# A graph layer on one core: GpSimd's edge round as four gathers and then four scatters instead of two and two in turn

## The chip, the core and the metric

The kernel runs on one core of a Trainium2 chip. The engines of the core have a queue of instructions each and run side by side: TensorE (PE, with PEld for its weight loads), VectorE (DVE), ScalarE (ACT), GpSimd (POOL) and SyncE (SP), which here only starts DMAs. They wait for each other through semaphores. The metric is the time of one execution on the device in microseconds (us), median of several runs. The profile is that of one execution.

## The reference

One message-passing layer of a graph network over 50,000 nodes and 50,000 edges. A node has 160 features: 64 scalars and 32 vectors of 3. `src` and `dst` are the two ends of each edge; messages are computed from node `dst` and summed at node `src`.

```python
h = jnp.maximum(_layernorm(x, axis=-1), 0.0)
xj = h[dst]; s = xj[:, :64]; v = xj[:, 64:].reshape(e, 32, 3)
m0 = s @ Wm_ss * dist * INV8 + jnp.einsum('eui,ei->eu', v, r_vec) @ Wm_vv * (INV_SQRT3 * INV_SQRT32)
m1 = (s @ Wm_sv)[:, :, None] * r_vec[:, None, :] * INV8 + jnp.einsum('eui,uw->ewi', v, Wm_vs) * dist[:, :, None] * INV_SQRT32
m0 = m0 + s @ Lm_s * INV8
m1 = m1 + jnp.einsum('eui,uw->ewi', v, Lm_v) * INV_SQRT32
agg = jax.ops.segment_sum(jnp.concatenate([m0, m1.reshape(e, 96)], axis=-1), src, num_segments=n)
u0, u1 = ...      # products of h with agg, summed over weights Wu_ss, Wu_vv, Wu_sv, Wu_vs, plus linear terms
out = x + h + jnp.concatenate([u0, u1.reshape(n, 96)], axis=-1)
```

## The kernel before

There are two stages. `edges` computes the messages and adds them up in `agg`, a table in DRAM with a row of 160 numbers per node. `nodes` then reads `agg` and computes the update of the nodes. The second stage starts when all engines have finished the first, and the change doesn't touch it.

`edges` takes the edges in 100 rounds of 500 (`R` = 125 partitions by `SUB` = 4 groups `a`), and one tile of 500 nodes beside them in each round, whose normalized features are stored for the node stage. Every engine runs its own `body(n, v)` with rounds in flight one behind another:

- SyncE loads the indices `dst_i` of round n + 3, the node rows `xn` of n + 1 and the edge data (`src_i`, `row_i`, `at`) of n, and stores `ht` of n - 2.
- GpSimd, in its body n, **gathers** the rows `xg` of round n + 2 from `x` by `dst_i` (four indirect DMAs, one for each group `a`), and **scatters** the sums `total` of round n - 3 to `agg` by `to_i` (four indirect DMAs that add to the rows in DRAM).
- VectorE, in its body n: messages (`msg`) of n - 2 in two pairs, between them statistics of `xn` and `xg` of n (L398, L401), the index `to_i` of n - 3 from `total` (L445 to L453), and the matrix `same` of n - 1.
- ScalarE: the copy `total` of n - 3 out of PSUM (`sum_out`, L565), and of round n the scaled rows `hg` (L527, L528).
- TensorE: transposes, the products of the messages (L629 to L632) and the sums of messages with equal `src` within the 500 (L643).

Two scatters of different rounds may have a row in common, and the additions of two such DMAs in flight could get lost. So the first scatter of round n waits until all of round n - 1 have landed: `pool.wait_ge(added, n * 16 * SUB)`, since each DMA raises `added` by 16 when it has landed. Within a round the rows are distinct: the 500 edges are summed by `src` first, and only the first edge of each `src` carries the sum to the table.

`xg` has four buffers (`NX`), `total` and `to_i` have two. So `sum_out` of round n waits on `added` for the scatters of round n - 2, and the index of round n as well. A gather of round n waits on `dst_in` for its indices and on `h_ready` until ScalarE has used the rows of n - 4.

The two kinds of DMA alternate by halves: `gather(n + 2, .., half)` and `scatter(n - 3, .., half)` for half 0 and then half 1; the waits stand in half 0. Bodies 98 to 102 have no gathers left and are four scatters in a row.

GpSimd, VectorE, ScalarE, TensorE and SyncE run 8 rounds written out, then a loop with 4 rounds to a turn, and the last ones written out again.

Of the kernel before, what the change touches and what calls it, by code (L numbers as in the profile page):

```python
# [15 lines left out]
SUB = 4  # L16
# [147 lines left out]
def edges(nc, ctx, N, ET, x, x_t, src_col, src_row, dst_col, attr_t, consts, agg, hs, hv, ident, edge_w, prepared):  # L164
# [10 lines left out]
    def sem(name):  # L175
        return ctx.enter_context(nc.semaphore(name))

    NX = 4
# [38 lines left out]
    dst_in = [sem(f"dst_in{v}") for v in range(NX)]  # L217
# [10 lines left out]
    h_ready = sem("h_ready")  # L228
# [9 lines left out]
    total_ready = sem("total_ready")  # L238
    index_ready = sem("index_ready")
    added = sem("added")  # L240
# [9 lines left out]
    def is0(n):  # L250
        return isinstance(n, int) and n == 0
# [77 lines left out]
    @block.gpsimd  # L329
    def _(pool):  # L330
        def started():

            pool.sem_inc(passed, 1)

        def gather(n, v, half):
            if half == 0:
                pool.wait_ge(dst_in[v], (n - v) * (16 // NX) + 16)
                if not (isinstance(n, int) and n < NX):
                    pool.wait_ge(h_ready, n - (NX - 1))
                started()  # L340
            for a in (2 * half, 2 * half + 1):
                pool.indirect_dma_start(xg[v][:, a, :], None, x,  # L342
                                        bass.IndirectOffsetOnAxis(ap=dst_i[v][:, a:a + 1], axis=0))\
                    .then_inc(gathered[v], 16)

        def scatter(n, u, half):

            if half == 0:
                pool.wait_ge(total_ready, n + 1)
                pool.wait_ge(index_ready, n + 1)  # L350
                if is0(n):
                    table_clear(pool)
                else:
                    pool.wait_ge(added, n * 16 * SUB)
            started()
            for a in (2 * half, 2 * half + 1):
                pool.indirect_dma_start(agg, bass.IndirectOffsetOnAxis(ap=to_i[u][:, a:a + 1], axis=0),  # L357
                                        total[u][:, a, 0:D], None, compute_op=ALU.add)\
                    .then_inc(added, 16)

        for n in range(2):
            for half in range(2):
                gather(n, n, half)

        def body(n, v):
            u = v % 2
            if isinstance(n, int) and n < 2:
                clear_some(pool, n * pieces // 2, (n + 1) * pieces // 2)
            for half in range(2):
                if not (isinstance(n, int) and n + 2 >= ET):  # L370
                    gather(n + 2, (v + 2) % NX, half)
                if not (isinstance(n, int) and n < 3):
                    scatter(n - 3, 1 - u, half)

        for n in range(2 * NX):
            body(n, n % NX)
        with pool.Fori(2, ET // NX - 1) as i:
            for v in range(NX):
                body(i * NX + v, v)
        for n in range(ET - NX, ET + 3):  # L380
            body(n, n % NX)
        pool.wait_ge(added, ET * 16 * SUB)
# [899 lines left out]
```

## Time and profile before

| | |
|---|---|
| median of 3 runs | 6470.67 us (6458.12 to 6477.71) |
| the profiled execution | 6471.93 us |
| its span, first to last instruction | 6469.8 us |
| GpSimd busy in the span | 5720.5 us (88%) |
| VectorE busy | 5806.0 us (90%) |
| TensorE matmuls busy | 5850.4 us (90%) |
| ScalarE busy | 2683.3 us (41%) |
| mean granted clock of TensorE | 0.97 |

The time of the runs is a little longer than the span, since it includes what lies around the first and the last instruction. The shares are averages over two stages that have different limits, so they say little here: what bounds a stage is to be read from the stage alone, in time and by what each engine waits for. In the views, "issue" as a releaser means that the engine waited for nothing that the profile shows.

### The profile page before, as it was taken

How to read it: one execution, taken by the hardware profiler on the slowest of the kernel's cores; microseconds unless marked ns; L12 is line 12 of the kernel's file. 1: busy time of each engine (PE TensorE's matmuls, PEld its weight loads, DVE VectorE, ACT ScalarE, POOL GpSimd, SP SyncE). 2: the span in 40 equal slices, each digit the busy share in tenths (PEclk: the TensorE clock that was granted, in tenths of full speed). 3: DMA queues.
4: the chain of work that ended last, by engine and by line, in shares of the span. 5: the costliest groups of instructions: out<-in, count | busy, mean ns of one | idle time of the engine just before them, and what ended most of it. 6: DMA issues, size and time to landing. Idle time of an engine off the chain costs nothing.

```text
span 6469.8 us, 126726 instructions
## 1 busy us (share of the span) xinstructions
PE 5850.4 (90%) x40600; PEld 2719.0 (42%) x40600; DVE 5806.0 (90%) x9628; ACT 2683.3 (41%) x4701; POOL 5720.5 (88%) x2729
## 2 busy tenths in 40 slices
PE   4888888888859999999999999999999999999998
PEld 3888888888812222222222222222222222222222
DVE  4777777777759999999999999999999999999999
ACT  3555555555523434333333333333333333333333
POOL 4777777777769999999999999999999999999998
PEclk7999999999979999999999999999999999999999
DMA  7545555544467777777777777777777777676764
GB/s 267 95 92 95 95 94 94 94 89 91 88 136 164 162 163 162 162 163 162 164 162 164 162 163 163 163 162 164 161 163 161 164 160 165 159 167 158 167 158 114
DMA packets 521543, 943.22 MB, mean 146 GB/s; under 512 B 232236, under 2 KB 395676, under 8 KB 505260
## 3 DMA queue, kind: packets, MB, share of 16 engines
q1 hardware_dynamic: 319388, 844.07, 56.7%
q0 software_dynamic: 202000, 97.69, 9.0%
q14 instruction: 132, 1.08, 0.0%
q8 instruction: 23, 0.38, 0.0%
HBM read 745.65 MB, written 194.52 MB: 145 GB/s over the span
## 4 chain that ended last, share of the span: by engine, by line
DVE 34%; PE 24%; issue 10%; ACT 1%; DVEq 1%; DMA 0%; SPq 0%; ACTq 0%
DVE P L1033 27%; DVE VP L1033 8%; PE U L1117 7%; PE U L1101 7%; PE ring L1077 3%; PE prep L1151 2%; PE U L1106 1%; PE U L1139 1%; PE prep L1152 1%; PE prep L1067 1%; ACT ring L974 1%; PE prep L1069 1%; DVEq L1025 0%; ACT st L945 0%; DMA v_more<-sum_vectors 0%
## 5 line engine op out<-in xcount | busy, mean ns | idle before, releaser
L914 POOL TENSOR_TENSOR G<-s_a,s_more 128x1000 f32<-128x1000 f32 x1100 | 2540.4, 2340 | 34.8 <-DMA s_more<-sum_scalars 34.8
L1101 PE MATMUL U<-P,sum_w 128*32 128x500 f32 x9600 | 1605.0, 588 | 213.7 <-DVE P L1033 213.7
L1033 DVE TENSOR_TENSOR VP<-ring,v_a 128x1000 f32<-128x1000 f32 x1200 | 1361.0, 1190 | 59.9 <-ACT ring L974 59.9
L1033 DVE TENSOR_TENSOR P<-ring,v_b 128x1500 f32<-128x1500 f32 x800 | 1369.2, 1711 | 47.1 <-PE U L1101 47.1
L1033 DVE TENSOR_TENSOR P<-ring,v_a 128x1500 f32<-128x1500 f32 x800 | 1368.1, 1710 | 0.0
L1139 PE MATMUL U<-VP,w_vv 128*32 128x500 f32 x2400 | 1214.6, 588 | 0.0
L1117 PE MATMUL U<-G,w_ss 128*32 128x500 f32 x8800 | 1201.2, 589 | 0.0
L974 ACT ACTIVATE ring<-v_more 128x500 f32<-128x500 f32 x900 | 532.8, 592 | 1500.6 <-DVE P L1033 1490.0
L921 POOL TENSOR_TENSOR VP<-VP 128x1000 f32<-128x1000 f32 x400 | 932.8, 2332 | 190.5 <-DVE VP L1033 190.3
L357 POOL DMA_INDIRECT agg<-total,to_i x400 | 815.4, 2039 | 292.9 <-DMA agg<-total,to_i 159.1
L924 POOL TENSOR_TENSOR VP<-VP 128x1000 f32<-128x1000 f32 x400 | 938.3, 2346 | 31.4
L1077 PE MATMUL ring<-s_a,w_u 64*128 64x500 f32 x1600 | 882.8, 632 | 53.6 <-DVE VP L1033 21.5
L1077 PE MATMUL ring<-s_b,w_u 64*128 64x500 f32 x1600 | 882.8, 632 | 0.0
L1101 PEld LDWEIGHTS U<-P,sum_w 128*32 128x32 f32 x9600 | 321.2, 108 | 1307.3 <-DVE P L1033 896.0
L643 PE MATMUL acc<-msg,same 125*125 125x164 f32 x3200 | 784.4, 400 | 0.9 <-ACT total L565 0.9
L643 PEld LDWEIGHTS acc<-msg,same 125*125 125x125 f32 x3200 | 752.8, 324 | 1.1 <-issue 1.1
L342 POOL DMA_INDIRECT xg<-x,dst_i x400 | 507.7, 1269 | 187.1 <-issue 124.1
L1033 DVE TENSOR_TENSOR P<-ring,s_a 128x1000 f32<-128x1000 f32 (+1 forms) x400 | 580.4, 1451 | 0.0
L1117 PE MATMUL U<-P,w_ss 128*32 128x500 f32 x4000 | 573.6, 585 | 0.2
L629 PE MATMUL lin<-edge_w,turned 128*125 128x256 f32 x800 | 299.9, 461 | 271.8 <-DVE msg L465 271.4
L1077 PEld LDWEIGHTS ring<-s_a,w_u 64*128 64x128 f32 x1600 | 235.7, 185 | 673.8 <-DVE VP L1033 467.7
L1117 PEld LDWEIGHTS U<-G,w_ss 128*32 128x32 f32 x8800 | 237.1, 109 | 664.6 <-issue 508.9
(81 smaller groups left out, 7189.7 us busy)
## 6 DMA issues: line engine op xcount, KB each, us to landing
v_more<-sum_vectors SPq DMA_DIRECT2D x400, 562.5 KB, 9.2
s_a<-h_scalars SPq DMA_DIRECT2D x100, 1000.0 KB, 11.6
v_a<-h_vectors SPq DMA_DIRECT2D x200, 375.0 KB, 6.5
v_b<-sum_vectors SPq DMA_DIRECT2D x400, 187.5 KB, 5.3
s_more<-sum_scalars SPq DMA_DIRECT2D x600, 125.0 KB, 2.7
sum_vectors<-st SPq DMA_DIRECT2D x600, 62.5 KB, 1.7
agg<-zeros POOLq DMA_DIRECT2D x25, 1262.5 KB, 40.9
xn<-x SPq DMA_DIRECT2D x100, 312.5 KB
```

The costliest lines, as they stand in the source:

```text
L342: pool.indirect_dma_start(xg[v][:, a, :], None, x, bass.IndirectOffsetOnAxis(ap=dst_i[v][:, a:a + 1], axis=0))\
L357: pool.indirect_dma_start(agg, bass.IndirectOffsetOnAxis(ap=to_i[u][:, a:a + 1], axis=0), total[u][:, a, 0:D], None, compute_op=ALU.add)\
L643: ins = nc.tensor.matmul(acc[0:R, a, 0:D + SUB], same[u][:, b, a:T:SUB], msg[u][:, b, :], start=(b == 0), stop=(b == SUB - 1))
L914: nc.gpsimd.tensor_tensor(G[g % NB][:, :, :], s_a[u][:, j0:j0 + JG, :], s_more[:, k - 1, :].unsqueeze(1).broadcast_to((128, JG, T)), ALU.m ...
L921: nc.gpsimd.tensor_tensor(vp[:, 0, :, :], vp[:, 0, :, :], vp[:, 1, :, :], ALU.add)\
L924: nc.gpsimd.tensor_tensor(vp[:, 0, :, :], vp[:, 0, :, :], vp[:, 2, :, :], ALU.add)\
L974: nc.scalar.activation(ring[n % NR][:, 0:T], frm, ACT.Copy).then_inc(copied, 1)
L1033: nc.vector.tensor_tensor(out, ring[n % NR][:, 0:T].unsqueeze(1).broadcast_to((128, out.shape[1], T)), b, ALU.mult).then_inc(made, 1)
L1077: nc.tensor.matmul(ring[(n + side) % NR][:, 0:T], w_u[S * side:S * side + S, 128 * k:128 * k + 128], frm, start=True, stop=True).then_inc( ...
L1101: return nc.tensor.matmul(to, w, moving, start=start, stop=(at == stops[g] and end))
L1117: ins = nc.tensor.matmul(to, w[:, V * half:V * half + V], p[:, m, :], start=False, stop=(at == stops[m % 2] and m >= size - 2))
L1139: return nc.tensor.matmul(to, w[:, V * half:V * half + V], moving, start=(n == first_ride and not half), stop=(n == last_ride))
```

## The change

`gather` and `scatter` lose their parameter `half` and issue all four DMAs at once; the waits stand ahead of the four. A body is then: wait, four gathers, wait, four scatters.

```diff
-            for a in (2 * half, 2 * half + 1):
+            for a in range(SUB):
                 pool.indirect_dma_start(xg[v][:, a, :], None, x,
...
-        def scatter(n, u, half):
-
-            if half == 0:
-                pool.wait_ge(total_ready, n + 1)
-                pool.wait_ge(index_ready, n + 1)
-                if is0(n):
-                    table_clear(pool)
-                else:
-                    pool.wait_ge(added, n * 16 * SUB)
+        def scatter(n, u):
+
+            pool.wait_ge(total_ready, n + 1)
+            pool.wait_ge(index_ready, n + 1)
+            if is0(n):
+                table_clear(pool)
+            else:
+                pool.wait_ge(added, n * 16 * SUB)
             started()
-            for a in (2 * half, 2 * half + 1):
+            for a in range(SUB):
                 pool.indirect_dma_start(agg, bass.IndirectOffsetOnAxis(ap=to_i[u][:, a:a + 1], axis=0),
...
-            for half in range(2):
-                if not (isinstance(n, int) and n + 2 >= ET):
-                    gather(n + 2, (v + 2) % NX, half)
-                if not (isinstance(n, int) and n < 3):
-                    scatter(n - 3, 1 - u, half)
+            if not (isinstance(n, int) and n + 2 >= ET):
+                gather(n + 2, (v + 2) % NX)
+            if not (isinstance(n, int) and n < 3):
+                scatter(n - 3, 1 - u)
```

GpSimd's queue at the first round of its loop, before: gathers write `xg`, scatters write `agg`, and the wait for the landed scatters is the one on `added`.

```order
51 L339 REGISTER_ALU [waits dst_in2]
52 L342 DMA xg<-x,dst_i 125x160 [waits h_ready]
53 L342 DMA xg<-x,dst_i 125x160
54 L349 REGISTER_ALU
55 L354 ISA [waits index_ready,total_ready]
56 L357 DMA agg<-total,to_i 50500x160 [waits added]
57 L357 DMA agg<-total,to_i 50500x160
58 L342 DMA xg<-x,dst_i 125x160 x2
59 L357 DMA agg<-total,to_i 50500x160 x2
```

The same place after.

```order
41 L338 REGISTER_ALU [waits dst_in2]
42 L341 DMA xg<-x,dst_i 125x160 [waits h_ready]
43 L341 DMA xg<-x,dst_i 125x160 x3
44 L347 REGISTER_ALU
45 L352 ISA [waits index_ready,total_ready]
46 L355 DMA agg<-total,to_i 50500x160 [waits added]
47 L355 DMA agg<-total,to_i 50500x160 x3
```

Two gathers have moved ahead of the wait on `added`; behind it stand four scatters in a row.

GpSimd's queue where the gathers end, before: the last round with gathers and the first without.

```order
92 L342 DMA xg<-x,dst_i 125x160 [waits dst_in3,h_ready]
93 L342 DMA xg<-x,dst_i 125x160
94 L357 DMA agg<-total,to_i 50500x160 [waits added,total_ready,index_ready]
95 L357 DMA agg<-total,to_i 50500x160
96 L342 DMA xg<-x,dst_i 125x160 x2
97 L357 DMA agg<-total,to_i 50500x160 x2
98 L357 DMA agg<-total,to_i 50500x160 [waits added,total_ready,index_ready]
99 L357 DMA agg<-total,to_i 50500x160 x3
```

Here too the change moves the second two gathers (row 96) ahead of row 94; rows 98 and 99, and the four bodies behind them, are the same in both kernels. The instructions and waits of the other engines are the same in both.

## Rows read from the trace of the kernel before

**Rows 1.** Busy time by stretch: from:to, its length, then each engine's busy us.

```profile
core 0: us, PE busy (x) PEld busy (x) DVE busy (x) ACT busy (x) POOL busy (x), PEclk, DMA share, GB/s
128.00:165.00 37.00, 37.00 (x217) 36.32 (x216) 33.54 (x177) 24.66 (x63) 26.66 (x16) 1.00 0.53 102
165.00:1735.00 1570.00, 1367.96 (x7378) 1308.64 (x7378) 1142.93 (x5805) 830.94 (x2026) 1218.51 (x736) 0.92 0.50 93
1750.00:1791.00 41.00, 35.69 (x176) 34.52 (x176) 21.50 (x103) 13.59 (x31) 24.11 (x12) 0.92 0.41 57
1817.00:6469.80 4652.80, 4364.80 (x32600) 1297.90 (x32600) 4560.33 (x3300) 1779.69 (x2500) 4383.89 (x1900) 1.00 0.71 161
```

**Rows 2.** GpSimd's groups, 165 to 1735 us: busy us, mean ns, idle before.

```profile
L357 POOL DMA_INDIRECT agg<-total,to_i x368 | 750.9, 2041 | 239.4 <-DMA agg<-total,to_i 146.4 <-issue 87.4 <-ACT total L565 5.6
L342 POOL DMA_INDIRECT xg<-x,dst_i x368 | 467.6, 1271 | 112.1 <-issue 111.8 <-ACT hg L528 0.3
```

**Rows 3.** GpSimd in time, half a round: start us, duration us, instruction, idle before.

```profile
1020.53 2.02 POOL L357 DMA_INDIRECT agg<-total,to_i  x1 [0.30 <-issue]
1022.86 2.00 POOL L357 DMA_INDIRECT agg<-total,to_i  x1 [0.30 <-issue]
1025.16 1.36 POOL L342 DMA_INDIRECT xg<-x,dst_i  x1 [0.30 <-issue]
1026.83 1.24 POOL L342 DMA_INDIRECT xg<-x,dst_i  x1 [0.31 <-issue]
1029.46 2.02 POOL L357 DMA_INDIRECT agg<-total,to_i  x1 [1.39 <-DMA agg<-total,to_i]
```

**Rows 4.** Waits, 165 to 1735 us: who for whom, us in total, times, longest.

```profile
DVE stats L401 <- DMA xg<-x,dst_i: 207.3, 69, 6.1
...
ACT total L565 <- DMA agg<-total,to_i: 186.5, 67, 5.0
...
POOL agg L357 <- DMA agg<-total,to_i: 146.4, 86, 4.3
...
DVE msg L472 <- issue: 90.0, 22, 5.3
...
DVE msg L472 <- ACT msg L559: 28.0, 23, 1.8
```

**Rows 5.** GpSimd in time at its longest wait; two gathers lie between.

```profile
1273.99 2.00 POOL L357 DMA_INDIRECT agg<-total,to_i  x1 [0.30 <-issue]
...
1283.39 2.02 POOL L357 DMA_INDIRECT agg<-total,to_i  x1 [4.28 <-DMA agg<-total,to_i]
```

**Rows 6.** GpSimd in time where the gathers end: first scatters of rounds.

```profile
1735.37 2.02 POOL L357 DMA_INDIRECT agg<-total,to_i  x1 [1.82 <-ACT total L565]
...
1751.79 1.98 POOL L357 DMA_INDIRECT agg<-total,to_i  x1 [4.18 <-ACT total L565]
...
1765.20 1.98 POOL L357 DMA_INDIRECT agg<-total,to_i  x1 [4.41 <-DMA agg<-total,to_i]
...
1772.23 1.98 POOL L357 DMA_INDIRECT agg<-total,to_i  x1 [0.30 <-issue]
1778.30 1.98 POOL L357 DMA_INDIRECT agg<-total,to_i  x1 [4.09 <-DMA agg<-total,to_i]
```

**Rows 7.** GpSimd in time, the first scatters of the first three rounds.

```profile
128.12 2.08 POOL L357 DMA_INDIRECT agg<-total,to_i  x1 [15.19 <-DVE to_i L453]
...
148.03 2.02 POOL L357 DMA_INDIRECT agg<-total,to_i  x1 [4.44 <-issue]
...
165.03 2.02 POOL L357 DMA_INDIRECT agg<-total,to_i  x1 [1.55 <-issue]
```

**Rows 8.** ScalarE and VectorE in time: a copy of sums and its index.

```profile
1015.12 0.72 ACT L565 ACTIVATE total<-acc 125x656 f32<-125x656 f32 x1 [3.63 <-PE acc L643]
...
1016.50 0.16 DVE L453 TENSOR_TENSOR to_i<-to_f,col_f 125x4 int32<-125x4 f32 x1
```

**Rows 9.** VectorE in time: node statistics of two rounds, three rounds apart.

```profile
131.65 1.00 DVE L398 BATCH_NORM_STATS2 stats<-xn 125x6 f32<-125x160 f32 x4
...
172.95 0.99 DVE L398 BATCH_NORM_STATS2 stats<-xn 125x6 f32<-125x160 f32 x4
```

More of the change, by code:

```diff
@@ L333, in started, with gather @@
             pool.sem_inc(passed, 1)
-        def gather(n, v, half):
-            if half == 0:
[L337 to L340, printed above, removed]
-            for a in (2 * half, 2 * half + 1):
+        def gather(n, v):
+            pool.wait_ge(dst_in[v], (n - v) * (16 // NX) + 16)
+            if not (isinstance(n, int) and n < NX):
+                pool.wait_ge(h_ready, n - (NX - 1))
+            started()
+            for a in range(SUB):
                 pool.indirect_dma_start(xg[v][:, a, :], None, x,
@@ L344, in gather @@
                     .then_inc(gathered[v], 16)
-        def scatter(n, u, half):
-            if half == 0:
-                pool.wait_ge(total_ready, n + 1)
-                pool.wait_ge(index_ready, n + 1)
-                if is0(n):
-                    table_clear(pool)
-                else:
-                    pool.wait_ge(added, n * 16 * SUB)
+        def scatter(n, u):
[5 more added lines that the diff above has]
+                pool.wait_ge(added, n * 16 * SUB)
             started()
-            for a in (2 * half, 2 * half + 1):
+            for a in range(SUB):
                 pool.indirect_dma_start(agg, bass.IndirectOffsetOnAxis(ap=to_i[u][:, a:a + 1], axis=0),
@@ L361, in _ @@
         for n in range(2):
-            for half in range(2):
-                gather(n, n, half)
+            gather(n, n)
         def body(n, v):
@@ L368, in body @@
                 clear_some(pool, n * pieces // 2, (n + 1) * pieces // 2)
-            for half in range(2):
-                if not (isinstance(n, int) and n + 2 >= ET):
-                    gather(n + 2, (v + 2) % NX, half)
-                if not (isinstance(n, int) and n < 3):
-                    scatter(n - 3, 1 - u, half)
+            if not (isinstance(n, int) and n + 2 >= ET):
+                gather(n + 2, (v + 2) % NX)
+            if not (isinstance(n, int) and n < 3):
+                scatter(n - 3, 1 - u)
         for n in range(2 * NX):
```

## Prediction, made before the changed kernel was run

> **What bounds the kernel now.** I read four views: busy time by stretch, grouped instructions, GpSimd's instructions in time, and the waits. The busy time by stretch [rows 1] shows two stages. From 1817.0 us to the end runs the node stage, 4652.8 us at full clock, which the change doesn't touch: it only starts earlier or later. From 128 us on runs the edge stage in rounds, and there lies the whole question. The grouped instructions of GpSimd [rows 2] show what it does in the 1570.0 us from the third scatter round to the last but five: 368 scatters and 368 gathers, 92 rounds of 4 and 4, one round each 17.07 us. Busy 750.9 + 467.6 us and idle 239.4 + 112.1 us are together exactly 1570.0, so GpSimd's string of instructions is the stretch. The question is what its idle time is. Most of it is the gap of about 0.30 us that stands ahead of every one of its instructions [rows 3]: 736 x 0.305 = 224.5 us. Two views name the rest: 146.4 us in 86 waits for earlier scatters to land [rows 4], and 5.6 us of waits for ScalarE's sums [rows 2]. GpSimd waits for no vector or tensor work beyond that, while VectorE waits 207.3 us for gathered rows and ScalarE 186.5 us for scatters to land [rows 4]: both wait for GpSimd. So it bounds the edge stage, by its own work and by one wait a round.
>
> One round in time [rows 3] shows that wait. The last scatter of a round ends at 1022.86 + 2.00 = 1024.86. Two gathers follow, and then the next round's first scatter, which must not start before all four have landed, starts at 1029.46: 4.60 us after the end. The two gathers fill 3.2 us of these, and the rest is idle. The longest such gap is 1283.39 - 1275.99 = 7.40 us [rows 5].
>
> **The edit.** It puts the four gathers of a round ahead of its first scatter. Two gathers move from behind the wait to ahead of it. Nothing is added or taken away except one semaphore increment a round, which I cost at nothing, since the gap before a second pair of scatters is the same 0.30 us as before any other [rows 3]. No instruction moves on the other engines, and on SyncE's queue only the times of the loads of indices can shift.
>
> **What GpSimd gains.** With four gathers behind a round's last scatter, the next scatter can't come before 4 x (1.27 + 0.305) + 0.305 = 6.6 us after its end, where two gathers fill 2 x 1.575 + 0.305 = 3.45 us. A landing within 6.6 us costs nothing any more. The 86 waits have a mean of 146.4 / 86 = 1.70 us, a gap of 4.85 us with the two gathers. The floor of the stretch is busy time and gaps alone: 750.9 + 467.6 + 224.5 = 1443.0 us, or 15.7 us a round; that is 127.0 us less than 1570.0. From that I take back what sticks out beyond 6.6 us: the longest gap of 7.40 us sticks out by 0.8, and 11 gaps of the stretch are longer than 6.6 us, by 0.4 in the mean, so 4 us.
>
> **Does a landing take longer when four scatters run in a row?** The trace shows it: behind the last gather the rounds are already four scatters and nothing else [rows 6]. Between the end of the fourth and the next start lie 4.09 us once and 4.41 us the round before, no more than behind two scatters. The other traffic is a little less there (DMA share 0.41 against 0.50 [rows 1]), so this is the lower bound; as upper one stands the longest gap, 7.40 us, in every round: then 0.8 us stay in each, 74 us in all.
>
> Beside this row stands a rule. The Trainium skill, "DMA: Bandwidth & Descriptors", section "Anatomy of one DMA — SWDGE (gpsimd) path", fits a GpSimd DMA as a fixed 2.0 us plus its bytes by 436 GB/s. For 125 rows of 640 B that is an estimate of 2.2 us, less than the two gathers that cover it today, and by it the reorder would bring nothing. The gaps of 4.09 to 7.40 us in this trace [rows 5, 6] contradict it for scatters that add, and I go by them.
>
> **Head and tail.** Between the first scatter at 128.12 and the third at 165.03 lie 36.9 us [rows 7], where two rounds at the floor take 31.4. Of the 5.5 us between, 1.2 are the second wait, which is covered; ahead of the 148.03 scatter stand 4.44 us that no landing ended, and I leave them (bounds 0 and 4.1 of gain). At the other end the round from 1735.37 to 1751.79 still holds two gathers behind two scatters [rows 6]; in the new order these have gone before the first. It becomes four scatters and a landing, 13.4 us as its successors (1778.30 - 1765.20 = 13.1), not 16.4: 3 us.
>
> **Who comes to wait.** Scatters now come later than the gathers of their round. ScalarE copies a round's sums into the buffer from which the scatter two rounds before read, so it waits for that landing. From the start of such a copy to the end of the index that VectorE makes from it pass 1016.66 - 1015.12 = 1.5 us [rows 8]. So with the landing 4.1 us into a GpSimd round, the sums are ready 5.6 us into it, and the scatter that wants them comes a whole round and four gathers after that round's start, at 15.7 + 6.3 us. That leaves 16 us of slack; today it is as much (17.1 + 3.2 + 1.7 us against 5.6), and GpSimd's wait for it is 5.6 us in 92 rounds [rows 2]. The gathers land earlier than today against the same landing: VectorE's wait for gathered rows goes, and ScalarE's for landed scatters takes its place as the one that holds the compute engines in step.
>
> **Can they keep step at 15.7?** In the first rounds, when gathered rows were in stock, VectorE's rounds begin at 131.65 and, three later, at 172.95 [rows 9]: 13.8 us a round, and TensorE was busy 37.00 of 37.00 us at full clock [rows 1]. In the main stretch VectorE stands still 22 times, every fourth round, for 90.0 / 22 = 4.1 us by "issue" ahead of its messages [rows 4], the turn of its loop. And TensorE's granted clock was 0.92 on average [rows 1], 16% of the time at 1.2 GHz, which costs it 8%: 5.5 us in four rounds. Upper bound for four rounds: 4 x 13.8 + 4.1 + 5.5 = 64.8 us. Lower, by today's rounds less the wait for gathered rows: 4 x (1570.0 - 207.3 - 28.0) / 92 = 58.0 us (28.0 being the waits for ScalarE's messages [rows 4], which follow such waits). GpSimd's floor is 4 x 15.7 = 62.8. I take the middle, 61.4, since the clock mostly falls behind waits of which the gathers' share goes. GpSimd stays the bound, with little to spare.
>
> **Sum.** 127.0 - 4 + 1.2 + 3 = 127 us off the profiled execution's 6471.93 us, hence 6344.7. The median of the three runs is 1.3 us lower: **6343 us**.
>
> **Rivals.**
> (a) The compute engines become the bound. For: the upper bound of 64.8 us. Against: VectorE is busy 1142.9 of 1570 us [rows 1], and a lag of 16 us is free. At 64.8 the stretch takes 23 x 64.8 = 1490 us and the gain is 80 + 4: **6387**.
> (b) Landings lengthen to the longest seen, under traffic that falls differently: of the 127 us then 57 are left, **6414**. Against: rows 6.
> (c) No change: the wait ends with something other than the last scatter's landing, and just moves along. It would stand ahead of the first scatter as before. Against: the releaser that the waits view names [rows 4]. **6471**. The rule of the skill named above ends here too.
> (d) Slower: four scatters in a row pile up at the DMA engines, and each beyond the second adds to the landing of the last. It decides at 1.6 us for each: 4.8 + 2 x 1.6 = 8.0 us leaves the 1.4 us idle of today. If each added a whole issue interval, 2.33 us, the gap would be 9.5 us, 2.9 idle instead of 1.4 a round, 92 x 1.5 = 138 us more: **6609**. Against: rows 6 again, where four followed each other at 2.3 us and nothing piled up.
>
> **How the numbers follow.** Forecast 0.68, (a) 0.14, (b) 0.07, (c) 0.05, (d) 0.06. About 0.3% (19 us) is what a measurement tells from no change. Faster: 0.68 + 0.14 + 0.07 = 0.89; same 0.05; slower 0.06. The range reaches down to 6325, 18 us below the forecast: the 4 us of the head, 4 us of landings that no longer stick out, and 0.1 us a round if instructions are nearer to their shortest (2.00 and 1.24 us [rows 3]) than to their mean. Upward it takes in (a) with something to spare, to 6400; beyond it are most of (b), (c) and (d).
>
> **What would show it.** The same number of rounds at 15.7 us; GpSimd's wait for landed scatters a few us in all; its four gathers and four scatters with 0.30 us between all of them; VectorE's wait for gathered rows under a quarter of 207.3 us, ScalarE's for landings above 186.5; TensorE's share higher. If the round is longer and GpSimd waits for "total" or "to_i", it is (a); if it waits for "agg" in most rounds, (b) or (d). I would be wrong in the mechanism if a gather came to wait for something.

## The result, and the profile after

The changed kernel takes **6321.99 us** in the median of four runs (6317.54 to 6323.91), beside it the kernel before 6464.4 us (6457.72 to 6477.71): a ratio of **0.978**, 95% interval 0.9764 to 0.9796. It is faster by 142 us; forecast were 6343 us, a ratio of 0.980, and a range from 6325. The profiled execution took 6320.96 us, with a span of 6318.8 us against 6469.8 before, 151.0 us less.

GpSimd's groups in the stretch from the third to the 95th scatter round, now 161 to 1591 us (busy us, mean ns of one, idle before), answer to [rows 2]:

```profile
L355 POOL DMA_INDIRECT agg<-total,to_i x368 | 748.3, 2033 | 113.9 <-issue 111.5 <-DMA agg<-total,to_i 1.5 <-DVE to_i L449 0.9
L341 POOL DMA_INDIRECT xg<-x,dst_i x368 | 455.7, 1238 | 112.2 <-issue 103.6 <-DMA agg<-total,to_i 8.5
```

The same 92 rounds fit into 1430 us instead of 1570, 15.54 us a round instead of 17.07. Idle time fell from 351.5 to 226.1 us, by 125.4, and what is left is the gap of 0.30 us ahead of each of 736 instructions and one wait of 1.5 us. Busy time fell too, from 1218.5 to 1204.0 us, by 14.5: the gathers take 1.238 us in the mean and took 1.271.

One round in time (start us, duration us, instruction, idle before) answers to [rows 3]:

```profile
1016.27 2.04 POOL L355 DMA_INDIRECT agg<-total,to_i  x1 [0.30 <-issue]
1018.62 2.19 POOL L355 DMA_INDIRECT agg<-total,to_i  x1 [0.31 <-issue]
1021.11 1.98 POOL L355 DMA_INDIRECT agg<-total,to_i  x1 [0.30 <-issue]
1023.40 1.98 POOL L355 DMA_INDIRECT agg<-total,to_i  x1 [0.30 <-issue]
1025.68 1.26 POOL L341 DMA_INDIRECT xg<-x,dst_i  x1 [0.30 <-issue]
1027.25 1.24 POOL L341 DMA_INDIRECT xg<-x,dst_i  x1 [0.30 <-issue]
1028.79 1.21 POOL L341 DMA_INDIRECT xg<-x,dst_i  x1 [0.30 <-issue]
1030.31 1.21 POOL L341 DMA_INDIRECT xg<-x,dst_i  x1 [0.31 <-issue]
1031.83 2.14 POOL L355 DMA_INDIRECT agg<-total,to_i  x1 [0.30 <-issue]
```

No gap is longer than another. The reader should also look at the durations: the first gather of a run takes 1.26 us, the second 1.24, the third and fourth 1.21; the third and fourth scatter 1.98. Of the kernel before, the view of the scatters alone (shortest, median and longest in ns) has none under 2000:

```profile
L357 POOL DMA_INDIRECT agg<-total,to_i x368: 2000/2019/2249, 165.0 to 1728.4; - x184
```

The waits of the same stretch answer to [rows 4]:

```profile
ACT total L561 <- DMA agg<-total,to_i: 205.4, 46, 5.9
...
ACT total L561 <- PE acc L639: 161.5, 47, 3.7
DVE rank L441 <- ACT total L561: 144.8, 93, 3.5
...
DVE msg L468 <- issue: 92.2, 22, 5.0
...
PEld tr L602 <- ACT hg L524: 37.3, 42, 1.8
...
POOL agg L355 <- DMA agg<-total,to_i: 1.5, 1, 1.5
```

GpSimd waited 146.4 us for landed scatters and waits 1.5. VectorE waited 207.3 us for gathered rows; that row is gone altogether. ScalarE's wait for landed scatters is longer (205.4 against 186.5), fewer times, and of the waits in this view it alone now ties the compute engines to GpSimd.

The busy time by stretch answers to [rows 1]:

```profile
161.00:1591.00 1430.00, 1326.03 (x7424) 1280.71 (x7424) 1147.96 (x5841) 822.45 (x2037) 1203.94 (x736) 0.95 0.55 102
1672.00:6318.80 4646.80, 4364.12 (x32600) 1297.84 (x32600) 4560.23 (x3300) 1779.69 (x2500) 4383.69 (x1900) 1.00 0.71 161
```

TensorE is busy 93% of the stretch instead of 87%, at a granted clock of 0.95 instead of 0.92. The node stage is as it was: its busy times agree with [rows 1] to 0.7 us (this window starts a little nearer to the stage's first instructions).

Where the 151 us of the two profiled executions lie, by the starts of the rounds' first scatters:

| place | before | after | less |
|---|---|---|---|
| to the first scatter | 128.12 | 130.00 | -1.9 |
| first to third | 36.9 | 31.3 | 5.6 |
| third to 95th, idle time | 351.5 | 226.1 | 125.4 |
| third to 95th, busy time | 1218.5 | 1204.0 | 14.5 |
| 95th to 99th | 56.2 | 53.0 | 3.2 |
| from there to the end | 4678.2 | 4674.5 | 3.7 |

(The two middle rows stand for windows of whole microseconds; their sum by the starts is 140.3.)

### The profile page after: what moved, and what is told of

The parts are those of the page before. It is cut to its first block, busy times and chain, and to the rows that moved or that the text cites. A ratio compares the mean times of both kernels' runs of the same rounds, so it can differ in the third digit from the quotient of the medians.

```text
span 6318.8 us, 126626 instructions
## 1 busy us (share of the span) xinstructions
PE 5798.7 (92%) x40600; PEld 2682.5 (42%) x40600; DVE 5805.2 (92%) x9628; ACT 2670.3 (42%) x4701; POOL 5705.4 (90%) x2729
## 4 chain that ended last, share of the span: by engine, by line
DVE 35%; PE 25%; issue 11%; ACT 1%; DVEq 1%; DMA 0%; SPq 0%; ACTq 0%
DVE P L1029 27%; DVE VP L1029 8%; PE U L1113 7%; PE U L1097 7%; PE ring L1073 3%; PE prep L1147 2%; PE U L1102 2%; PE U L1135 1%; PE prep L1148 1%; PE prep L1063 1%; ACT ring L970 1%; PE prep L1065 1%; DVEq L1021 0%; ACT st L941 0%; DMA v_more<-sum_vectors 0%
## 5 line engine op out<-in xcount | busy, mean ns | idle before, releaser
L970 ACT ACTIVATE ring<-v_b 128x500 f32<-128x500 f32 x300 | 177.4, 592 | 563.5 <-DVE P L1029 559.2
```

Source lines behind the costliest of these rows:

```text
L970: nc.scalar.activation(ring[n % NR][:, 0:T], frm, ACT.Copy).then_inc(copied, 1)
```

## The experiments

Theory (**cover**): GpSimd's round is its own instructions plus what of a landing the gathers behind the last scatter don't hide. Rivals: the wait has another cause; the compute engines were the bound or are now. A second question came with the result: why the instructions got shorter, by 14.5 us.

**Three gathers ahead of the first scatter, one between the halves.**

```diff
-            for half in range(2):
-                if not (isinstance(n, int) and n + 2 >= ET):
-                    gather(n + 2, (v + 2) % NX, half)
-                if not (isinstance(n, int) and n < 3):
-                    scatter(n - 3, 1 - u, half)
+            for what, groups in (("g", (0, 1, 2)), ("s", (0, 1)), ("g", (3,)), ("s", (2, 3))):
+                if what == "g" and not (isinstance(n, int) and n + 2 >= ET):
+                    gather(n + 2, (v + 2) % NX, groups)
+                if what == "s" and not (isinstance(n, int) and n < 3):
+                    scatter(n - 3, 1 - u, groups)
```

> The kernel before with three gathers ahead of the first scatter instead of two, the fourth between the halves of the scatters; as many changes between the two kinds of DMA in a round as before. Theory: a round's first scatter waits for the landing of the last one, and each gather put between them hides 1.57 us of it. The gaps of the trace before, with three gathers as cover (5.0 us), would leave 0.30 us a round idle in place of 1.38: 99 us less in 92 rounds, 5 to 6 us more at head and tail, about 6358 us. GpSimd waits for landed scatters about 23 times. Rival (the wait has another cause and moves along, or the gain came from the order of the instructions alone): at most 10 us less than before, about 6460 us.

**One gather ahead, three between the halves.** Its one line against the kernel with three ahead:

```diff
-            for what, groups in (("g", (0, 1, 2)), ("s", (0, 1)), ("g", (3,)), ("s", (2, 3))):
+            for what, groups in (("g", (0,)), ("s", (0, 1)), ("g", (1, 2, 3)), ("s", (2, 3))):
```

> The kernel before with one gather ahead of the first scatter and three between the halves. Theory (cover): one gather hides 1.57 us less, so 2.95 us a round stay idle in place of 1.38: 145 us more, about 6605 us, and GpSimd's wait for landed scatters near 270 us in the stretch of 92 rounds. Rival (the wait is not for the landing): near 6464 us.

Measured: three ahead 6344.61 us, ratio 0.9825 (0.9808 to 0.9841); one ahead 6566.7 us, ratio **1.0167** (1.015 to 1.0184). GpSimd's groups in the 92 rounds, first with three ahead (1445.7 us of them), then with one (1661.2 us):

```profile
L357 POOL DMA_INDIRECT agg<-total,to_i x368 | 746.5, 2028 | 126.5 <-issue 114.2 <-DMA agg<-total,to_i 10.3 <-ACT total L564 1.9
L342 POOL DMA_INDIRECT xg<-x,dst_i x368 | 463.1, 1258 | 112.2 <-issue 100.3 <-DMA agg<-total,to_i 11.9
```

```profile
L357 POOL DMA_INDIRECT agg<-total,to_i x368 | 744.1, 2022 | 346.0 <-DMA agg<-total,to_i 248.6 <-issue 84.1 <-ACT total L564 13.3
L342 POOL DMA_INDIRECT xg<-x,dst_i x368 | 461.1, 1253 | 112.2 <-issue 112.2
```

With one, two, three and four gathers as cover the idle time ahead of the scatters is 346.0, 239.4, 126.5 and 113.9 us. The wait is for the landing, and the kernel follows it in both directions: from the profile before, the idle time rises by 107 us and the span by 96 with one ahead, and they fall by 113 and 129 us with three; most of the rest is that the instructions themselves are shorter in both kernels, by 13 and 9 us. "Another cause" falls. Both kernels were faster than expected, by 13 us (6358) and 38 us (6605). Per round the wait beyond the plain gap was 0.15 us against 0.30 expected with three, and 2.54 against 2.95 with one: landings come somewhat sooner than the trace of before had them, so a distribution of gaps read from one execution carries over to another order only roughly. In part it is the execution that was read: the second profile of before, below, waits 19 us less.

**Two and two in turn, without the wait.**

```diff
+    agg2 = nc.dram_tensor("agg2", [N + T, D], F32).ap()
...
-    added = sem("added")
+    added = [sem(f"added{u}") for u in range(2)]
...
-                else:
-                    pool.wait_ge(added, n * 16 * SUB)
+                elif not (isinstance(n, int) and n < 2):
+                    pool.wait_ge(added[u], (n - u) * 32)
...
-                pool.indirect_dma_start(agg, bass.IndirectOffsetOnAxis(ap=to_i[u][:, a:a + 1], axis=0),
+                pool.indirect_dma_start(aggs[u], bass.IndirectOffsetOnAxis(ap=to_i[u][:, a:a + 1], axis=0),
                                         total[u][:, a, 0:D], None, compute_op=ALU.add)\
-                    .then_inc(added, 16)
+                    .then_inc(added[u], 16)
```

> The order of before, two and two in turn, but the scatters of odd rounds go to a second table of their own with a semaphore of its own, so that a scatter waits only for those of two rounds before (landed long ago). The odd rounds' sums are left out of the table that the node stage reads. It takes the wait away and leaves the order, with its four changes between gathers and scatters in a round. Two theories of the 14.5 us by which the changed kernel's DMA instructions were shorter in 92 rounds (gathers 1.238 us against 1.271, scatters 2.033 against 2.041). (S) The first DMA of a kind behind one of the other kind takes some 0.04 to 0.05 us longer, and the new order has two changes a round instead of four: then this kernel keeps the long ones, a round takes 15.7 us and the kernel about 6464 - 127 - 5 = 6332 us, less up to 15 us at the tail, where no landing is waited for. (W) They became shorter because the waits are gone: 15.54 us a round, as in the changed kernel, about 6318 us less the tail's. The round's length in the stretch with gathers decides.

Measured: 6318.06 us, ratio 0.9782 (0.9766 to 0.9799). Its groups in 1440 us, the 92 rounds:

```profile
L358 POOL DMA_INDIRECT agg<-total,to_i x368 | 743.0, 2019 | 112.2 <-issue 102.4 <-DVE to_i L454 4.3 <-ACT hg L529 3.0
L343 POOL DMA_INDIRECT xg<-x,dst_i x369 | 473.9, 1284 | 112.5 <-issue 105.2 <-ACT hg L529 6.7 <-ACT total L566 0.3
```

A round is 15.65 us. Taking only the wait away from the old order gives back 130 of the 140 us; 10 us more belong to the order itself, by durations: gathers are at 1.284 us here and at 1.238 in the changed kernel, although neither waits for landings in these rounds. (The scatters go the other way, 2.019 against 2.033, which takes back 5 of the 17 us.) Between the 15.7 us of (S) and the 15.54 of (W), 15.65 is nearer to (S). That the kernel as a whole is as quick as the changed one is mostly due to its last rounds, in which it waits for no landing either: from the 95th to the 99th it takes 46.0 us, the changed kernel 53.0.

Its first rounds settle what a label stood for. Before the scatter at 148.03 stood 4.44 us by "issue" [rows 7]. Here the same instruction, the same order ahead of it:

```profile
141.08 1.41 POOL L343 DMA_INDIRECT xg<-x,dst_i  x1 [0.30 <-issue]
142.80 2.02 POOL L358 DMA_INDIRECT agg<-total,to_i  x1 [0.30 <-issue]
```

The only thing taken away is the wait for landed scatters, and the 4.44 us are gone with it. It was such a wait, without a releaser in the records.

**The changed kernel with half of its scatters.**

```diff
-            for a in range(SUB):
+            for a in range(2):
                 pool.indirect_dma_start(agg, bass.IndirectOffsetOnAxis(ap=to_i[u][:, a:a + 1], axis=0),
...
-                pool.wait_ge(added, n * 16 * SUB)
+                pool.wait_ge(added, n * 32)
```

> The changed kernel with two of a round's four scatters left out (half of the sums don't reach the table). GpSimd's round is then 15.54 - 2 x 2.33 = 10.9 us and can't be the bound, so the round shows the pace of the compute engines on their own. The prediction bounded this by 14.5 and 16.2 us and took 15.35. At 15.35 the kernel takes about 6322 - 92 x 0.19 = 6304 us, at 14.5 about 6226 us, at 13.8 (no loss at the turns of the loop) about 6162 us. If GpSimd's wait for ScalarE's sums and VectorE's index now stands in every round, the compute engines are the bound here.

Measured: 6241.57 us, ratio 0.966 (0.9642 to 0.9677). GpSimd's groups in 1367 us, 92 rounds:

```profile
L341 POOL DMA_INDIRECT xg<-x,dst_i x368 | 455.3, 1237 | 112.1 <-issue 110.9 <-DMA agg<-total,to_i 1.2
L355 POOL DMA_INDIRECT agg<-total,to_i x184 | 370.7, 2015 | 429.0 <-issue 413.0 <-DVE to_i L449 16.0
```

GpSimd now stands idle ahead of the scatters in every round, so something else sets the pace: 14.86 us a round. The releaser that the view prints is mostly "issue", so the label shows the index for 16.0 us only. The times show it for all: among the instruction's waits only the sums and the index are left, its own landings having as much cover as in the changed kernel, and in each of the 92 rounds the first scatter starts 0.95 to 1.13 us after VectorE's index is done. In the changed kernel that distance is 14.7 us in the mean. One round of this kernel:

```profile
895.90 0.16 DVE L449 TENSOR_TENSOR to_i<-to_f,col_f 125x4 int32<-125x4 f32 x1
...
897.17 2.03 POOL L355 DMA_INDIRECT agg<-total,to_i  x1 [3.54 <-issue]
```

VectorE in time shows how the pace is made up, three rounds of 13.6 to 13.7 us here and a longer one at the turn of the loop:

```profile
904.45 1.00 DVE L394 BATCH_NORM_STATS2 stats<-xn 125x6 f32<-125x160 f32 x4
918.14 1.00 DVE L394 BATCH_NORM_STATS2 stats<-xn 125x6 f32<-125x160 f32 x4
931.75 0.99 DVE L394 BATCH_NORM_STATS2 stats<-xn 125x6 f32<-125x160 f32 x4
945.39 0.99 DVE L394 BATCH_NORM_STATS2 stats<-xn 125x6 f32<-125x160 f32 x4
```

Four rounds are 59.5 us, where the prediction had put 61.4 between 58.0 and 64.8. GpSimd's 62.2 us for four rounds in the changed kernel bind with 2.7 us to spare.

**The kernel before, once more.**

> The kernel before, unchanged, for a second profile. The profiled execution from which the prediction was worked out took 6471.93 us; the median of seven runs is 6457.2. Theory: the executions of before differ by their waits for landed scatters, which are long (around 4 us) in every second round in one part of that trace, from 1247 to 1567 us. Then this profile shows an execution of 6455 to 6462 us with 120 to 135 us of these waits beyond the plain gaps in 92 rounds in place of about 127, and instruction times as before (gathers 1.27, scatters 2.04). Rival: the difference lies in the durations of the instructions, and the mean gather is nearer to 1.24 us.

Measured: 6453.14 us in a single run. Its groups in 1552 us, the 92 rounds:

```profile
L357 POOL DMA_INDIRECT agg<-total,to_i x368 | 751.9, 2043 | 220.4 <-DMA agg<-total,to_i 120.5 <-issue 93.8 <-ACT total L565 6.1
L342 POOL DMA_INDIRECT xg<-x,dst_i x368 | 467.3, 1270 | 112.2 <-issue 111.9 <-ACT hg L528 0.3
```

Durations agree with [rows 2] to 2 ns; the idle time ahead of the scatters is 220.4 us instead of 239.4. The 19 us by which the two executions differ lie there. Time and waits came out below what I had put: the time by 2 us (6455 to 6462), the waits beyond the plain gaps at 108 us instead of 120 to 135.

**Four and four, and one and one, with two tables.** Against the kernel with two and two in turn and two tables; first the line of four and four, then that of one and one, which takes its place:

```diff
-            for what, groups in (("g", (0, 1)), ("s", (0, 1)), ("g", (2, 3)), ("s", (2, 3))):
+            for what, groups in (("g", (0, 1, 2, 3)), ("s", (0, 1, 2, 3))):
...
+            for what, groups in (("g", (0,)), ("s", (0,)), ("g", (1,)), ("s", (1,)), ("g", (2,)), ("s", (2,)), ("g", (3,)), ("s", (3,))):
```

> The changed order, four and four, with the scatters of odd rounds to a second table and a semaphore of its own (the odd rounds' sums are left out of the table that the node stage reads), so that no scatter waits for the round before. Theory (S): the changed kernel has almost no wait left, so its rounds stay at 15.54 us, with two changes of kind a round; beside the two and two in turn with two tables (15.65 us) the order alone is worth 10 us in 92 rounds. The tail without waits gives 7 us. About 6313 us. Rival (W, durations hang on the waits and not on the order): as two and two in turn with two tables, 15.65 us a round.

> Two tables again (the odd rounds' sums left out of the one that is read), with gathers and scatters in turn one by one: eight changes of kind a round in place of four. Theory (S): every DMA now follows one of the other kind, and a round is some 0.05 to 0.1 us longer than two and two in turn (15.65): 15.70 to 15.75 us, about 6324 us. If the cheap ones are only the third and fourth of a run, then it is nearer to 15.65. Rival (W): 15.65 us or less, no ordering of the three kernels with two tables by the number of changes.

Measured: four and four 6301.97 us, ratio 0.9765 (0.9737 to 0.9792); one and one 6311.68 us, ratio 0.9781 (0.9753 to 0.9808). The groups, first four and four (1430 us for 92 rounds), then one and one (1432 us; the window holds one gather more):

```profile
L358 POOL DMA_INDIRECT agg<-total,to_i x368 | 749.4, 2036 | 112.1 <-issue 101.2 <-ACT hg L529 5.5 <-DVE to_i L454 5.5
L343 POOL DMA_INDIRECT xg<-x,dst_i x368 | 456.2, 1240 | 112.2 <-issue 107.3 <-ACT total L566 3.4 <-DMA agg<-total,to_i 0.9
```

```profile
L358 POOL DMA_INDIRECT agg<-total,to_i x368 | 741.4, 2015 | 112.2 <-issue 107.9 <-DVE to_i L454 1.8 <-ACT hg L529 1.5
L343 POOL DMA_INDIRECT xg<-x,dst_i x369 | 467.6, 1267 | 112.6 <-issue 106.8 <-ACT hg L529 2.4 <-DVE to_i L454 2.4
```

Four and four stays at 15.54 us a round, as in the changed kernel: nothing waits there any more, and a run of four scatters doesn't delay a landing enough to show. One and one is at 15.57, not at 15.70 to 15.75. So the three orders without waits stand at 15.54, 15.57 and 15.65 us with two, eight and four changes of kind: (S) in its form "each change costs" falls. (W) fails as well, since no kernel of the three waits. The busy time of GpSimd's 736 instructions in all profiles of this document, each for its 92 rounds, says both once more:

| kernel | changes of kind a round | idle ahead of the scatters, us | busy, us |
|---|---|---|---|
| before, two profiles | 4 | 239.4 and 220.4 | 1218.5 and 1219.2 |
| two and two in turn, two tables | 4 | 112.2 | 1215.6 |
| three ahead | 4 | 126.5 | 1209.6 |
| one and one, two tables | 8 | 112.2 | 1207.8 |
| four and four, two tables | 2 | 112.1 | 1205.6 |
| one ahead | 4 | 346.0 | 1205.2 |
| the changed kernel | 2 | 113.9 | 1204.0 |

One ahead waits longest of all and has short instructions, so the waits don't make them long; and it has as many changes of kind as the kernel before. Three ahead, one ahead and two and two in turn with two tables ran on the same chip, so no difference between chips separates them. Two and two in turn is the only order above 1210 us, with the wait and without it. What holds in every profile with such runs is that the third and fourth DMA of a run are 0.04 to 0.05 us quicker than the first, and two and two in turn has none of these. That can't be all of it, since one and one has none either. So the order is shown as the cause of some 10 us, but how it makes an instruction long stays open.

The DMA view of the same windows names the median time from issue to landing of a scatter, of those whose landing is in the records (about half), first with four and four, then with one and one:

```profile
agg<-total,to_i POOLq DMA_INDIRECT x368, 5.5
```

```profile
agg<-total,to_i POOLq DMA_INDIRECT x368, 5.5
```

It is 5.5 us in both, of which the instruction itself takes 2.0. In the median a scatter in a row of four lands no later than one that stands alone.

Four and four with two tables has a span 17.0 us shorter than the changed kernel. Of these 12.1 lie in the last rounds, where no gathers are left as cover: from the 95th to the 99th scatter round 40.9 us, in the changed kernel 53.0.

## Why the prediction was wrong

The mechanism of the stretch held: the wait for landings went, and GpSimd's string of instructions stayed the bound. The size was off, and the range, which reached only 18 us below the forecast, missed the median by 3 us. The step that failed is the floor.

- **What bounds the stage.** Right. GpSimd's string of instructions, with one wait a round for landed scatters; both directions of the cover experiments and the two tables show it.
- **The floor of busy time and gaps: the term that was mis-sized.** The prediction took GpSimd's durations over from the old order. That made 1443.0 us; measured are 1430. Idle time fell by 125.4 us, where 123 were forecast, but busy time by 14.5 us, where nothing was. About 10 of these belong to the order, by the pair with two tables. It had been put down only as a bound of 0.1 us a round, and was 0.16. The prediction's own rows had room for it: with every instruction at the shortest that it names, 2.00 and 1.24 us, a round with its gaps is 15.4 us, 26 us less in 92 rounds, of which the range took 9. The range's lower end allowed for three things, the head, the landings and the durations, and all three came in together: about 4.4, 2.4 and 14.5 us for the 4, 4 and 9 allowed, beside 3.7 us at the end that no term had.
- **Landings that stick out.** 4 us were taken back; one wait of 1.5 us was left.
- **The head.** Misread. 1.2 us were counted and 4.1 left aside because the trace called that wait "issue". It was a wait for a landing, as the two tables show; the stretch gave 5.6 us. Its gap from the end of the round's last scatter was 7.8 us, so the 7.40 us that served as the longest gap wasn't the longest.
- **The tail.** 3 us forecast, 3.2 measured. Not foreseen: a pause of 3.69 us by "issue" in the middle of the last four scatters of both executions of before (3.55 in the second) isn't there in the changed kernel; that is the last 3.7 us of the table. With one and with three ahead it is there as well (3.74 and 3.73 us). What it was I haven't tested.
- **Four scatters in a row.** Right: rival (d) has no place, and (b) neither. The row of the old tail, with four scatters behind each other and a gap of 4.09 us, was the best one to read it from, and the 5.5 us from issue to landing with four in a row and with one alone say it directly.
- **The rule of the Trainium skill.** The Trainium skill, "DMA: Bandwidth & Descriptors", section "Anatomy of one DMA — SWDGE (gpsimd) path", from whose fit the prediction made an estimate of 2.2 us for such a DMA, would have left nothing to gain from four gathers instead of two. The trace doesn't agree: a scatter took 5.5 us from issue to landing in the two kernels whose records tell of it. The idle time of 346.0, 239.4, 126.5 and 113.9 us with one to four gathers says that most of these scatters land later than two gathers (3.45 us) after their end and nearly all within four (6.6 us).
- **Who comes to wait.** Right: VectorE's wait for gathered rows went from 207.3 us to none, ScalarE's for landings rose to 205.4, and GpSimd doesn't wait for either.
- **Can they keep step.** Right in sign; the compute engines alone need 14.86 us a round, where 15.35 was taken, so they were near the lower bound. Rival (a) missed by 2.7 us in four rounds.
- **The execution it started from.** Its 6471.93 us stand 15 us above the median of seven later runs, 6457.2, and 22 above that of seven more, 6450.1, beside the last three kernels; and the two profiled executions of before differ in just the waits that the change takes away. So the saving is larger from one and smaller from the other (151 us between the two profiles, 142 between the medians), while the time after is the floor either way. The miss of 21 us in that time is the floor's and the ends', not this one's.

## What to carry to other kernels

Where an engine must wait for its own DMAs to land before it may issue the next ones, put all of its independent issues between the last of the one and the first of the next; what the cover is worth can be read from the gap between them, and whether a longer run delays its own landing from any place where the old order already has such a run. When the wait is gone, the floor is the engine's own instructions, and these must not be taken as fixed: leave the range as much room for their durations as the rows show, down to the shortest of each kind. And a wait labelled "issue" ahead of an instruction that carries a semaphore wait may well be that wait.

## What was not expected of the hardware

- GpSimd's indirect DMAs of one size depend on what stands ahead of them: gathers of 125 rows took, in the median, 1.26 us as the first of a run, 1.24 as the second, 1.21 as the third and fourth; scatters of the changed kernel 2.03 and 2.01 as first and second and 1.98 as third and fourth, each the median of 92. With gathers and scatters in turn one by one, where each is the first of its run, they took 1.24 and 2.00.
- Scatters of 125 rows that add took 5.5 us from issue to landing in the median, in a row of four as well as one by one; 2.0 of these are GpSimd's own.
- Between two executions of the same kernel before, the waits for landed scatters differed by 19 us in 92 rounds, with the durations of the instructions the same to 2 ns.
